# Feed-forward, 16-head attention, feed-forward on one chip: order of the opening and the tail, and number forms of a few products

## The edit

- The opening: TensorE does the down products of chunk 0 ahead of the low half of chunk 1's gates, and puts the transposes of chunk 0's attention input between the down products of chunk 1. VectorE does chunk 0's statistics straight behind its residual add, with the multiplications of chunk 1 after them. The first queries and keys go ahead of the values, and the scores of step 0 ahead of the second chunk's queries and keys. Two small warming matmuls go. GpSimd, ScalarE and VectorE are put in a matching order: ScalarE loads the table of the exponential later, rounds the second group of query and key weights behind the first queries, and rounds the second group of value weights between the exponentials of steps 0 and 1.
- The first eight heads' values of row tiles 2 and 3 become split products (three fp32r products each instead of one plain fp32), for which GpSimd splits the value weights of that group too.
- The scores of tile 0 (128 columns) of pairs 2 to 7 become one plain fp32 product instead of three fp32r ones. Columns 0 to 127 of the queries and keys are copied in fp32 by one more ScalarE and one more VectorE copy a pair, and two of the splitting instructions work on 384 columns instead of 512.
- The tail: one VectorE reciprocal goes ahead of a copy, one half of the last norm moves from ScalarE to VectorE, and the gate, up and down products have another order.

```diff
@@ -64,8 +64,8 @@
...
         wv = sb("wv", [P, HEADS * DH])
-        wv_hi = sb("wv_hi", [P, SEQ], FP32R)
-        wv_lo = sb("wv_lo", [P, SEQ], FP32R)
+        wv_hi = [sb(f"wv_hi{g}", [P, SEQ], FP32R) for g in range(2)]
+        wv_lo = [sb(f"wv_lo{g}", [P, SEQ], FP32R) for g in range(2)]
         wo = sb("wo", [P, PAIRS, P])
@@ -158,7 +158,7 @@
...
         gate_weights_ready, up_weights_ready, down_weights_ready = sem("gate_weights_ready"), sem("up_weights_ready"), sem("down_weights_ready")
-        first_wqk_hi_ready = sem("first_wqk_hi_ready")
+        first_wqk_hi_ready, first_wv_hi_ready = sem("first_wqk_hi_ready"), sem("first_wv_hi_ready")
         wqk_hi_ready, wqk_lo_ready = sem("wqk_hi_ready"), sem("wqk_lo_ready")
@@ -170,6 +170,7 @@
...
         queries_hi_ready, queries_lo_ready = sem("queries_hi_ready"), sem("queries_lo_ready")
+        queries_first_ready, keys_first_ready = sem("queries_first_ready"), sem("keys_first_ready")
         keys_hi_ready, keys_lo_ready, values_copied = sem("keys_hi_ready"), sem("keys_lo_ready"), sem("values_copied")
@@ -274,18 +275,20 @@
...
             weights_rest(pair_cols(1))
-            for c in range(CHUNKS):
-                factors(CHUNKS + c)
-
-            pool.wait_ge(normed_ready[0], 2 * CHUNKS)
+            factors(CHUNKS)
+
+            pool.wait_ge(normed_ready[0], CHUNKS + 1)
+            pool.wait_ge(v_loaded[0], 16)
+            pool.tensor_copy(wv_hi[0][:, :], wv[:, value_cols(0)]).then_inc(first_wv_hi_ready, 1)
             pool.wait_ge(xa_ready, 1)
...
             pool.tensor_tensor(chunk(xa_lo, 0), chunk(xa_f, 0), chunk(xa_hi, 0).bitcast(FP32), ALU.subtract).then_inc(first_xa_lo_ready, 1)
+            factors(CHUNKS + 1)
+
             pool.wait_ge(xa_lo_ready, 1)
-            qk_weights_lo(1)
-            pool.wait_ge(wv_hi_ready, 1)
-            pool.tensor_tensor(wv_lo[:, :], wv[:, value_cols(1)], wv_hi[:, :].bitcast(FP32), ALU.subtract).then_inc(wv_lo_ready, 1)
+            pool.wait_ge(first_wv_hi_ready, 1)
+            pool.tensor_tensor(wv_lo[0][:, :], wv[:, value_cols(0)], wv_hi[0][:, :].bitcast(FP32), ALU.subtract).then_inc(wv_lo_ready, 1)
 
@@ -297,12 +300,16 @@
...
                 normalise(s)
-            pool.wait_ge(bias_loaded, 16)
-            for c in range(CHUNKS):
-                pool.tensor_tensor(chunk(xres, c), chunk(xres, c), bout[:, :], ALU.add).then_inc(bias_added, 1)
+            qk_weights_lo(1)
+            pool.wait_ge(wv_hi_ready, 1)
+            pool.tensor_tensor(wv_lo[1][:, :], wv[:, value_cols(1)], wv_hi[1][:, :].bitcast(FP32), ALU.subtract).then_inc(wv_lo_ready, 1)
             for n in range(LAST):
...
                     normalise(s)
+                if n == 1:
+                    pool.wait_ge(bias_loaded, 16)
+                    for c in range(CHUNKS):
+                        pool.tensor_tensor(chunk(xres, c), chunk(xres, c), bout[:, :], ALU.add).then_inc(bias_added, 1)
                 if n in (0, 2):
@@ -346,8 +353,6 @@
...
                 silu(1, j)
-            load_table(ACT.Exp)
-            qk_weights_hi(1)
 
@@ -380,13 +385,17 @@
...
 
+            def queries_first(n):
+                act.wait_ge(queries_done, n - 1)
+                act.activation(q_sb[n % 2][:, 0:P], b_o[:, 0:P], ACT.Copy, scale=SM_SCALE).then_inc(queries_first_ready, 1)
+
             def copy_values(kt):
...
                 act.wait_ge(queries_done, n - 1)
-                act.activation(q_hi[n % 2][:, :], b_o[:, :], ACT.Copy, scale=SM_SCALE).then_inc(queries_hi_ready, 1)
+                act.activation(q_hi[n % 2][:, P:], b_o[:, P:], ACT.Copy, scale=SM_SCALE).then_inc(queries_hi_ready, 1)
 
@@ -399,17 +408,20 @@
...
             attn_input(0)
+            load_table(ACT.Exp)
+            early_queries(0)
+            early_v(0, b_o)
             normed(CHUNKS + 1)
-            early_v(0, b_o)
-            early_queries(0)
+            early_v(1, b_x)
             attn_input(1)
-            early_v(1, b_x)
             early_queries(1)
+            qk_weights_hi(1)
+            exponentials(0, 0)
+            exponentials(0, 1)
             act.wait_ge(v_loaded[1], 16)
-            act.activation(wv_hi[:, :], wv[:, value_cols(1)], ACT.Copy).then_inc(wv_hi_ready, 1)
-            for s in range(2):
-                exponentials(s, 0)
-                exponentials(s, 1)
+            act.activation(wv_hi[1][:, :], wv[:, value_cols(1)], ACT.Copy).then_inc(wv_hi_ready, 1)
+            exponentials(1, 0)
+            exponentials(1, 1)
             act.wait_ge(early_q_done, 3)
@@ -430,6 +442,7 @@
...
                     copy_values(n)
+                queries_first(n + 2)
                 queries_hi(n + 2)
@@ -443,7 +456,6 @@
...
             input_hi(a)
-            normed(CHUNKS + b)
             for j in range(HJ):
@@ -512,6 +524,16 @@
...
                                          ALU.mult, ALU.add).then_inc(ffn_added, 1)
+
+            def second_split():
+                dve.wait_ge(xa_ready, 2)
+                dve.tensor_copy(chunk(xa_hi, 1), chunk(xa_f, 1)).then_inc(xa_hi_ready, 1)
+                dve.wait_ge(xa_hi_ready, 1)
+                dve.tensor_tensor(chunk(xa_lo, 1), chunk(xa_f, 1), chunk(xa_hi, 1).bitcast(FP32), ALU.subtract).then_inc(xa_lo_ready, 1)
+
+            def early_keys(c):
+                dve.wait_ge(early_k_done, c + 1)
+                dve.tensor_copy(chunk(k_sb[0], c), chunk(b_k0, c)).then_inc(early_k_ready, 1)
 
@@ -523,34 +545,28 @@
...
             dve.tensor_copy(wffn[:, HID:2 * HID], wffn_i[:, HID:2 * HID]).then_inc(up_weights_ready, 1)
-            input_lo(1)
             for j in range(HJ):
                 hidden(0, j)
+            input_lo(1)
             a, b = CHUNKS, CHUNKS + 1
             ffn_add(0)
-            hidden(1, 0)
             dve.wait_ge(ffn_added, 1)
             stats(a)
-            hidden(1, 1)
             moments(a)
             variances(a, ATTN_EPS)
-            hidden(1, 2)
+            hidden(1, 0)
             centred(a)
             normed(a)
+            hidden(1, 1)
+            hidden(1, 2)
             ffn_add(1)
             dve.wait_ge(ffn_added, 2)
-            norm(b, ATTN_EPS)
+            stats(b)
+            moments(b)
+            variances(b, ATTN_EPS)
+            early_keys(0)
+            centred(b)
             normed(b)
-
-            def second_split():
-                dve.wait_ge(xa_ready, 2)
-                dve.tensor_copy(chunk(xa_hi, 1), chunk(xa_f, 1)).then_inc(xa_hi_ready, 1)
-                dve.wait_ge(xa_hi_ready, 1)
-                dve.tensor_tensor(chunk(xa_lo, 1), chunk(xa_f, 1), chunk(xa_hi, 1).bitcast(FP32), ALU.subtract).then_inc(xa_lo_ready, 1)
-
-            def early_keys(c):
-                dve.wait_ge(early_k_done, c + 1)
-                dve.tensor_copy(chunk(k_sb[0], c), chunk(b_k0, c)).then_inc(early_k_ready, 1)
 
@@ -581,13 +597,17 @@
...
 
+            def keys_first(n):
+                dve.wait_ge(keys_done, n - 1)
+                dve.tensor_copy(k_sb[n % 2][:, 0:P], b_k[:, 0:P]).then_inc(keys_first_ready, 1)
+
             def keys_lo(n):
...
                 dve.wait_ge(queries_hi_ready, n - 1)
-                dve.scalar_tensor_tensor(q_lo[n % 2][:, :], b_o[:, :], SM_SCALE, q_hi[n % 2][:, :].bitcast(FP32),
+                dve.scalar_tensor_tensor(q_lo[n % 2][:, P:], b_o[:, P:], SM_SCALE, q_hi[n % 2][:, P:].bitcast(FP32),
                                          ALU.mult, ALU.subtract).then_inc(queries_lo_ready, 1)
@@ -596,7 +616,6 @@
...
 
-            early_keys(0)
             second_split()
@@ -635,6 +654,7 @@
...
                 recips(3 * n + 5, 1)
+                keys_first(n + 2)
                 queries_lo(n + 2)
@@ -645,8 +665,8 @@
...
             copy_probs(3 * LAST)
+            recips(3 * LAST + 2, 0)
             copy_probs(3 * LAST + 1)
-            recips(3 * LAST + 2, 0)
             recips(3 * LAST + 2, 1)
@@ -661,6 +681,7 @@
...
             normed(nb)
+            dve.tensor_scalar(xn[:, nb, P:CT], xc[:, nb, P:CT], rstd[:, nb, 1:2], None, ALU.mult).then_inc(normed_ready[1], 1)
             for j in range(HJ):
@@ -699,12 +720,14 @@
...
 
-            def gates(m):
+            def gates_hi(m):
                 if m == 0:
...
                     gate_up(m, 0, j, xT_hi, True, False)
+
+            def gates_lo(m):
                 pe.wait_ge(xT_lo_ready, m + 1)
@@ -742,22 +765,6 @@
...
 
-            pe.wait_ge(zeros_ready, 1)
-            warm(10, b_x)
-            warm(3, b_x, P)
-            pe.wait_ge(ident_ready, 2)
-            ffn_input(0)
-            warm(5, b_x, P)
-            gates(0)
-            ffn_input(1)
-            ups(0)
-            gates(1)
-            for j in range(HJ):
-                down(0, j)
-            ups(1)
-            for j in range(HJ):
-                down(1, j)
-
             def attn_input(c):
@@ -773,6 +780,10 @@
...
                 return pe.matmul(into[:, :], xa_f[:, kt * P:(kt + 1) * P], wv[:, value_cols(0)], start=True, stop=True)
+
```

(64 more changed lines are left out.)

## What the kernel has to compute

```python
x = x + 0.5 * ffn(layernorm(x), w_gate, w_up, w_down)      # weights int32 * 1/127, hidden 384
x = x + attn(layernorm(x), gamma, beta, w_qkv, w_out, b_out)
x = x + 0.5 * ffn(layernorm(x), w_gate, w_up, w_down)

def ffn(x, wg, wu, wd):
    return (silu(x @ wg.T) * (x @ wu.T)) @ wd.T

def attn(x, gamma, beta, w_qkv, w_out, b_out):
    xn = (x - mu) / sqrt(var + 1e-5) * gamma + beta        # the norm is in here
    q, k, v = split(xn @ w_qkv.T)                          # 16 heads of 64
    sim = causal(q @ k.T * 64 ** -0.5)
    return softmax(sim) @ v @ w_out.T + b_out
```

## Baseline

| | |
|---|---|
| measured, 3 runs | median 105.06 us (104.92 to 105.15) |
| profiled execution | 104.97 us; span of its slowest core 103.2 us |
| spans of the 8 cores | 102.6 to 103.2 us |
| granted TensorE clock | 1.0 on seven cores, 0.997 on one |
| busy: PE, PEld, DVE, ACT, POOL | 97.4, 76.2, 79.0, 72.6, 48.3 us |
| chain that ended last | PE 76%, DVE 13%, ACT 4%, POOL 2%, issue 1% |

### One profiled run, no edit

How to read it: one execution, slowest core, us unless ns; L and a number is a source line. 1 busy time by engine, 2 the same in 40 slices (tenths; PEclk the granted TensorE clock), 3 DMA queues, 4 the chain that set the end, 5 groups by cost and what they waited for, 6 DMA issues and landing times.

```text
span 103.2 us, 2803 instructions; the slowest of 8 cores (102.6 to 103.2 us)
## 1 busy us (share of the span) xinstructions
PE 97.4 (94%) x1051; PEld 76.2 (74%) x1051; DVE 79.0 (77%) x296; ACT 72.6 (70%) x213; POOL 48.3 (47%) x90
## 2 busy tenths in 40 slices
PE   5999989999999999999999999999999999999990
PEld 2378856552858898897898889879779896877880
DVE  1585585498996799789879969989989979277561
ACT  5336935769969669966966995796696699494620
POOL 5326026569709745811983690294096072622000
DMA  1998920000000000000000000000000000000002
GB/s 58 206 279 172 377 102 0 0 10 3 0 0 6 3 0 0 6 0 0 0 6 3 0 0 6 0 0 6 0 3 0 6 0 0 6 0 0 0 11 91
DMA packets 2317, 3.52 MB, mean 34 GB/s; under 512 B 384, under 2 KB 1408, under 8 KB 2304
## 3 DMA queue, kind: packets, MB, share of 16 engines
q1 hardware_dynamic: 2304, 3.34, 11.6%
HBM read 3.08 MB, written 0.26 MB: 32 GB/s over the span
## 4 chain that ended last, share of the span: by engine, by line
PE 76%; DVE 13%; ACT 4%; POOL 2%; issue 1%; DVEq 0%; ACTq 0%
PE bank L864 14%; PE bank L798 13%; PE bank L823 9%; PE bank L676 5%; PE bank L891 5%; PE bank L688 5%; PE bank L740 4%; PE bank L700 4%; PE bank L775 4%; DVE bank L560 4%; PE bank L678 4%; PE bank L677 4%; DVE pt L571 3%; ACT prob L373 2%; PE bank L879 2%; PE bank L772 2%
## 5 line engine op out<-in xcount | busy, mean ns | idle before, releaser
L295 POOL TENSOR_SCALAR prob<-prob,rrec 128x128 f32<-128x128 f32 (+3 forms) x62 | 32.0, 530 | 30.0 <-DVE rrec L566 28.3
L373 ACT ACTIVATE prob<-bank,negm 128x128 f32<-128x128 f32 (+2 forms) x64 | 33.1, 538 | 7.8 <-DVE negm L560 7.8
L560 DVE CUSTOM_DVE_ANT_0 bank<-bank,mask 128x128 f32<-128x128 f32 (+2 forms) x64 | 29.6, 515 | 0.6 <-PE bank L798 0.6
L864 PE MATMUL bank<-pt,v 128*64 128x128 f32 (+1 forms) x288 | 19.4, 288 | 0.1
L864 PEld LDWEIGHTS bank<-pt,v 128*64 128x64 f32 x288 | 16.1, 137 | 3.8 <-issue 2.6
L380 ACT ACTIVATE pt<-bank 128x384 f32<-128x384 f32 (+1 forms) x24 | 11.8, 535 | 5.8 <-PE bank L823 5.7
L571 DVE COPY pt<-bank 128x384 f32<-128x384 f32 (+1 forms) x24 | 13.3, 597 | 2.1 <-PE bank L823 1.6
L373 ACT ACTIVATION_READ_ACCUMULATOR prob<-bank,negm 128x1 f32 x64 | 13.9, 217 | 0.0
L823 PEld LDWEIGHTS bank<-ident,prob 64*128 64x128 f32 x320 | 10.9, 139 | 2.2 <-ACT prob L373 0.8
L823 PE MATMUL bank<-ident,prob 64*128 64x64 f32 x320 | 12.3, 226 | 0.1
L252 POOL TENSOR_TENSOR rstd<-vareps,minus_half 128x2 f32<-128x2 f32 x6 | 4.3, 711 | 12.2 <-DVE vareps L475 12.2
(11 more groups left out here) (86 smaller groups left out, 165.8 us busy)
## 6 DMA issues: line engine op xcount, KB each, us to landing
wqk<-w_qk SPq DMA_DIRECT2D x4, 256.0 KB, 7.2
wffn_i<-w_ffn SPq DMA_DIRECT2D x3, 192.0 KB, 4.2
wv<-w_v SPq DMA_DIRECT2D x2, 256.0 KB, 6.3
wo<-w_o SPq DMA_DIRECT2D x1, 512.0 KB, 7.6
xres<-x SPq DMA_DIRECT2D x2, 128.0 KB, 2.3
out<-xres SPq DMA_DIRECT2D x2, 128.0 KB, 1.9
bout<-b_out SPq DMA_DIRECT2D x1, 128.0 KB, 7.4
vec<-vectors SPq DMA_DIRECT2D x1, 1.0 KB, 5.1
```

The source lines that it names most:

```text
L295: last = pool.tensor_scalar(cols, cols, stat(rrec, s, i, h), 1.0, ALU.mult, ALU.mult)
L373: last = act.activation(prob[h][:, s % SLOTS, cols], b_s[s % SLOTS][h][:, cols], ACT.Exp, bias=stat(negm, s, i, h), scale=-1.0, accum_out= ...
L560: last = dve.tensor_tensor_reduce(tile, tile, mask[:, SEQ - P * (q + 1):], scale=-1.0, scalar=-MASKED, op0=ALU.add, op1=ALU.min, accum_out ...
L864: last = pe.matmul(into[half(h), dst], v_sb[:, g, kt, head * DH:(head + 1) * DH], turned.rearrange("p b q -> p (b q)"), start=start and kt ...
```

## A guess before measuring

The prediction took TensorE to bound the main rounds, with the opening and tail passing through VectorE, ScalarE and GpSimd. 105.06 less 0.65 (rounds), 0.6 (opening) and 0.6 (tail) gave 103.2, set at 103.4 us for waits between engines; range 102.5 to 104.6.

## Measured

New time over old: 1.0122, so slower.

The changed kernel took 106.31 us (105.99 to 106.71), the kernel before 105.06 us: a ratio of 1.0122, with a 95% interval of 1.0086 to 1.0158. It is slower by 1.2%. The measured times are medians of fast executions; a few that ran up to 10% longer, whatever the kernel, are left out. The profiled execution took 106.71 us, with spans of 103.6 to 104.9 us on the eight cores and a granted clock of 0.997 to 1.0.

A forecast was written before the change was run, and what follows sets the result against it.

The forecast's parts named there:

- the prediction's sum for the opening: Opening: gains from chunk 0's earlier input and the shorter value tiles don't add up in full; 0.6 us counted for the whole.
- Chunk 0's input 1 us earlier, chunk 1 hardly earlier, the scores 0.7: Opening: three multiplications of 0.33 us leave chunk 0's path, its attention input comes about 1 us earlier, scores gain some 0.7.
- ScalarE's rounding of 0.6 us between the exponentials: Opening: step 1's exponentials stand behind a rounding of 0.6 us, one reason the opening's gains don't add up in full.
- The two value tiles 0.7 us less: Opening, TensorE: the two value tiles fall from 2.10 us to six products of 0.23, 0.7 us less.
- 0.65 us in the rounds: Main rounds, TensorE: a plain fp32 tile takes 0.24 us instead of 0.37, 0.13 less in each of five rounds.
- 0.6 us in the tail: Tail: GpSimd's normalising starts its first half earlier, 0.3 us; last norm on VectorE lets gates and a multiplication start sooner, 0.3.
- The rival in the prediction: Rounds: added copies delay VectorE's copies of transposed probabilities by 0.25 us a round, TensorE waits, 105.7 us; slower given 0.09.

## Afterwards

### Why the prediction was wrong

The prediction was 103.4 us, faster; the change made the kernel slower, 106.31 us against 105.06.

**The main cause, which the prediction didn't count at all: GpSimd and VectorE block each other.** The change moves two subtractions of GpSimd, 128x512 each and about 1.3 us long, from a stretch in which VectorE reads PSUM (19.4 to 21.9 us) to directly behind its first normalisations. There VectorE multiplies two blocks of 128x384 on which TensorE's next transposes wait. While a subtraction that began first runs, VectorE's multiplication doesn't get on: the two took 1.31 and 1.24 us, and 0.42 each when GpSimd waited until they were done. That one wait brought the changed kernel from 106.31 to 105.15 us (ratio to the kernel before 1.0122, and then 1.0001). With GpSimd's new order alone in the old kernel, the time rose to 105.75 us (1.0057): one of the multiplications took 1.23 us instead of 0.69, and the other, which began 0.20 us ahead of the subtraction, stayed at 0.44. The step that failed is the prediction's sum for the opening: it counted 0.6 us of gain there and nothing for GpSimd's moved work, and the traces show a loss of 1.54 us up to the scores behind these multiplications, 1.10 of it gone with the wait. The Trainium skill, in "SBUF — State Buffer", section "Who interferes with whom", says that a VectorE instruction which uses both of its port pairs and a GpSimd instruction exclude each other for the whole instruction, and that the order of issue decides which one blocks. This case's traces agree: the held multiplications ended 0.21 to 0.22 us behind the end of the GpSimd instruction that was running when they began, on every core, and a subtraction that had a multiplication waiting ahead of it took 1.38 us instead of 1.28.

**"Chunk 0's input 1 us earlier, chunk 1 hardly earlier, the scores 0.7."** The first part is right: 0.92 us. The second chunk came 0.48 us later (15.12 against 14.64 us from the first statistics), as its residual add moved from 11.14 to 11.84: TensorE takes transposes in between, and VectorE does two of the second chunk's three multiplications only behind the first chunk's norm. The first exponential started at 18.10 instead of 18.17. So the gain of 0.7 us was 0.07. The critical input of the softmax is the later chunk: VectorE splits that chunk and copies its keys ahead of the first maxima, and in the changed kernel with the chunks' old order on VectorE and TensorE, whose second chunk came 0.61 us later still, the first exponential came 0.61 us later too.

**"ScalarE's rounding of 0.6 us between the exponentials."** This was seen and mattered, but as a limit it was undersized. ScalarE works without a gap from the first exponential to the copies that free the scores' banks. So with GpSimd's wait in place the scores still started 0.44 us later than in the kernel before (24.79 against 24.35 us). With the rounding moved away from there (0.52 us in the chain), beside GpSimd's wait, they started at 24.51, and the kernel took 104.32 us (0.9929), 0.8 us less than with it there; the traces account for 0.5 of it, and the rest isn't explained.

**"The two value tiles 0.7 us less."** The products did become shorter, and nothing came of it: the changed kernel with GpSimd's wait took 104.88 us with plain values put back and 105.15 with split ones, and the scores behind them started at 24.79 us in both. The prediction summed a saving on TensorE in a stretch where TensorE waits for ScalarE and VectorE. It had allowed for part of that, not for all.

**"0.65 us in the rounds."** Right in kind, half in size: the kernel before with only the plain tile of scores took 104.81 us, a ratio of 0.9972, so 0.3 us. A round's scores took 1.90 us instead of 1.96, 0.06 and not 0.13. The term was the gap between the starts of two tiles' first products, 0.37 us, and that contains an overlap with the transposes ahead. Behind the last transpose the three products ended after 0.34 us, the plain one after 0.28.

**"0.6 us in the tail."** From the addition of attention's sum to the end it took 15.87 us instead of 16.28 in the traces, 0.41 less; no run had the tail alone.

**The rival in the prediction,** copies of 0.2 us a round that hold TensorE up, did not come: from 40 to 82 us the chain lies on VectorE's copies of the transposes for 1.3% of the time, against 3.9% in the kernel before, and the plain tile with its copies, alone in the kernel before, made it faster. The prediction gave a slower kernel a chance, but by that way; the loss lay in the opening: 1.78 us up to the first pair's products with values, against 0.32 us of gain in the rounds and 0.41 in the tail, which leaves 1.05 us in the traces and 1.25 us in the timings.

### What to carry to other kernels

Ask of every moved GpSimd instruction not only who waits for it, but what VectorE does on SBUF while it runs; here one wait that lets VectorE's critical instructions go first gave back 1.16 of the 1.25 us lost. A saving on the busiest engine counts only where the chain runs through it in that stretch, and the size of a short product is better taken from the ends than from the gap between two starts. When two chunks are handed on one after the other, it is the last one's arrival that sets what needs both.

### What the runs showed of the hardware

- An fp32 multiplication of 128x384 on VectorE in SBUF took 0.42 us alone and up to 1.31 us when GpSimd had begun a 128x512 fp32 subtraction 0.19 us before it. The profile shows that as busy time of VectorE, not as a wait.
- It isn't subtractions alone: the same multiplication took 0.69 us in the kernel before, behind a bias addition of GpSimd (128x256, 0.83 us) that had begun 0.36 us before it, and 0.58 us in the kernel with the rounding moved, behind a scaling of one 128x512 block by GpSimd (0.69 us) that had begun 0.33 us before it. Both ended 0.21 to 0.22 us behind GpSimd's instruction.
- VectorE's copies from PSUM, 1.61 us for three of 128x384, took the same 1.61 us while GpSimd's subtractions ran. The Trainium skill, in "Advanced Engine Details and Errata", section "VectorE Performance Modes", names source and destination in SBUF as a condition of the mode "2x-2p", which uses both ports; the trace agrees with it.
- Small operations are held too: with the old order of the chunks beside GpSimd's new one, a VectorE operation of 128x2 took 0.41 us instead of 0.17, and two centrings 0.96 instead of 0.48, while GpSimd was splitting a chunk. That both come from the same blocking is read from the timelines; no run had them alone.
